# Stated bounds and separate signals for the two path walks of an alignment layer

## The edit

The register that a chase loads is declared to lie between 0 and S = 1024. Before, no bounds were declared, and each use of the register as an index (in the copy, and in the next load) came with a check on the chip, the `SEQ_ASSERT` of the rows. Both chases used to count up one semaphore, and VectorE waited for both before the membership of either batch; now each chase has its own semaphore, and the membership of a batch waits for that one.

```diff
-    chased = semaphore("chased")
+    chased = [semaphore(f"chased{i}") for i in range(2)]
...
                 def chase(eng, copy, b):
+                    def entry(table, l, col):
+
+                        return eng.value_load(table[l:l + 1, col]).with_bounds(min_val=0, max_val=S)
+
                     eng.wait_ge(table_made, at(table_made, 1))
                     copy(HC[:, b, L - 1:L], column[:, S:S + 1])
-                    e = eng.value_load(to_column[2][32 * b + TAIL - 1:32 * b + TAIL, S:S + 1])
+                    e = entry(to_column[2], 32 * b + TAIL - 1, slice(S, S + 1))
...
                         if l >= P:
-                            e = eng.value_load(to_column[2][32 * b + l - P:32 * b + l - P + 1, bass.ds(e, 1)])
+                            e = entry(to_column[2], 32 * b + l - P, bass.ds(e, 1))
                         elif l:
-                            e = eng.value_load(to_column[b][l:l + 1, bass.ds(e, 1)])
-                    ins.then_inc(chased, 1)
+                            e = entry(to_column[b], l, bass.ds(e, 1))
+                    ins.then_inc(chased[b], 1)
...
                         dve.wait_ge(member_made, at(member_made, 1))
-                        dve.wait_ge(chased, at(chased, 2))
                         for b in range(B):
+                            dve.wait_ge(chased[b], at(chased[b], 1))
                             members(b, (0, P), HC[:, b, 0:P], path[:, b * S:(b + 1) * S], True)
                             dve.wait_ge(member_made, at(member_made, 2 + b))
```

More of the change, by code:

```diff
@@ L2456, in alignment @@
                         *((x, 16 * 4) for x in dist_stored), *((x, 32) for x in skewed), *((x, 32) for x in signs_stored), (path_in, 16 * (3 + 6)),
-                        (signs_by_row[0], 16 * 8), (signs_by_row[1], 16 * 4), (sign_made, NSTEP // 8 + 1), (table_made, 3), (tail_chased, 2), (chased, 2), (member_made, 3),
+                        (signs_by_row[0], 16 * 8), (signs_by_row[1], 16 * 4), (sign_made, NSTEP // 8 + 1), (table_made, 3), (tail_chased, 2), *((x, 1) for x in chased), (member_made, 3),
                         (column_in, 16), (tail_cleared, 1), (row_free, 3 + NSTEP), (row_made, NSTEP), (x_used, NT))
```

## The program it belongs to

```python
def _align_one(small, large):
    D = _pairwise_euclidean(small, large)      # 154 x 1024
    R = _dtw_cost(D)       # R[i,j] = D[i,j] + min(R[i-1,j-1], R[i-1,j], R[i,j-1])
    i_idx, j_idx, valid = _backtrack(R, T_small, T_large)   # from the last corner, one cell at a time
    contrib = small[i_idx] * valid[:, None]
    return jnp.zeros((T_large, d)).at[j_idx].add(contrib)
...
x = x + jnp.tanh(g_xattn[2]) * vmap(_align_one)(ctx_1024, _layernorm(x))
x = x + jnp.tanh(g_ffn[2]) * _L2_ffn_ref(_layernorm(x), ...)
```

## Baseline

| what | value |
|---|---|
| median of 3 runs | 2771.23 us (2770.02 to 2774.86) |
| the profiled execution | 2768.5 us, span 2766.7 us |
| TensorE busy (matmul) | 1959.1 us, 71% |
| VectorE busy | 1172.8 us, 42% |
| ScalarE busy | 845.8 us, 31% |
| GpSimd busy | 709.2 us, 26% |
| the stretch of the two chases | about 1799 to 1925 us of the span |
| busy in 1799 to 1925 us: TensorE, VectorE, ScalarE, GpSimd | 0.00, 17.57, 29.27, 37.56 us |

### Its profile

One profiled execution on the slowest core, in us unless ns is written; L12 is line 12 of the kernel. 1 busy time (PEld: TensorE's weight loads), 2 busy tenths in 40 slices (PEclk: granted clock), 3 DMA queues, 4 the chain that ended last, 5 costly groups with the idle time before them and its releaser, 6 DMA issues. The chain is left out here.

```text
span 2766.7 us, 40380 instructions
## 1 busy us (share of the span) xinstructions
PE 1959.1 (71%) x12717; PEld 1407.8 (51%) x12717; DVE 1172.8 (42%) x3387; ACT 845.8 (31%) x2452; POOL 709.2 (26%) x1241
## 2 busy tenths in 40 slices
PE   4975899939994978888636750001499994997796
PEld 3324899934453534444526720000499992454696
DVE  3565111144664766666352259821411114465111
ACT  2531111111772346666300121121111111675131
POOL 0120222211550012222102337631022221453121
PEclk8986899977996989999858975555599996898698
DMA  4112999930001222121016622100399972000595
GB/s 145 27 35 77 348 325 326 325 104 0 13 14 39 74 72 48 43 44 29 21 59 228 228 83 44 22 6 1 129 362 323 329 261 87 7 14 20 208 347 201
DMA packets 245908, 350.48 MB, mean 127 GB/s; under 512 B 34199, under 2 KB 197432, under 8 KB 244949
## 3 DMA queue, kind: packets, MB, share of 16 engines
q1 hardware_dynamic: 226645, 311.05, 34.7%
q0 software_dynamic: 18784, 36.08, 3.8%
q10 hardware_dynamic: 320, 1.44, 0.3%
HBM read 290.25 MB, written 47.22 MB: 122 GB/s over the span
## 5 line engine op out<-in xcount | busy, mean ns | idle before, releaser
L1069 PEld LDWEIGHTS banks<-e_xt,w 128*128 128x128 f32 x3488 | 415.3, 195 | 7.2 <-issue 1.4
L1069 PE MATMUL banks<-e_xt,w 128*128 128x128 f32 x3488 | 416.0, 278 | 1.1 <-DMA w<-in_L_ffn_w_dram 1.1
L1082 PE MATMUL banks<-w,XN 128*128 128x256 f32 x1744 | 396.1, 379 | 0.0
L1082 PEld LDWEIGHTS banks<-w,XN 128*128 128x128 f32 x1744 | 322.2, 190 | 39.0
L1121 ACT ACTIVATE XN<-banks 128x512 f32<-128x512 f32 x180 | 107.5, 597 | 654.4 <-PE banks L1069 654.4
L1042 POOL DMA_INDIRECT expert_results<-XN,dest x121 | 119.1, 984 | 588.0 <-DVE XN L1160 480.8
L1902 DVE TENSOR_REDUCE s_part_max<-banks 128x1 f32<-128x512 f32 (+1 forms) x320 | 190.8, 634 | 103.3 <-PE banks L1838 58.0
L1038 POOL DMA_INDIRECT XN<-expert_rows,source x121 | 117.6, 972 | 388.1 <-POOLq L765 218.6
L1943 ACT ACTIVATE s_PT<-banks 128x512 f32<-128x512 f32 (+3 forms) x384 | 173.9, 491 | 122.6 <-PE banks L1861 103.6
L2314 PE MATMUL banks<-t_CRP,XT 128*128 128x256 bf16 x48 | 9.1, 316 | 270.2 <-DVE XT L2399 270.2
L1147 DVE COPY e_xt<-banks 128x128 f32<-128x128 f32 x194 | 47.4, 286 | 351.0 <-PE banks L1060 351.0
(11 more groups left out here) (426 smaller groups left out, 3590.8 us busy)
## 6 DMA issues: line engine op xcount, KB each, us to landing
w<-in_L_ffn_w_dram SPq DMA_DIRECT2D x156, 1024.0 KB, 7.7
w<-in_L_ffn_W_dram SPq DMA_DIRECT2D x38, 1024.0 KB, 9.1
w<-in_L_ffn_w_dram SPq DMA_DIRECT2D x48, 512.0 KB, 4.9
expert_rows<-XN SPq DMA_DIRECT2D x5, 2048.0 KB, 8.3
XN<-expert_results SPq DMA_DIRECT2D x16, 512.0 KB, 6.5
XT<-expert_results SPq DMA_DIRECT2D x12, 512.0 KB, 8.1
s_QS<-q_parts SPq DMA_DIRECT2D x96, 64.0 KB, 2.9
s_KS<-k_parts SPq DMA_DIRECT2D x96, 64.0 KB, 3.0
```

What stands on the lines that cost most here:

```text
L1069: ins = nc.tensor.matmul(ps[:, H_OUT + par * 2 + f // 4, f % 4 * P:(f % 4 + 1) * P], w1[:, u, k, f * P:(f + 1) * P], xt[:, par, k, :], sta ...
L1082: ins = nc.tensor.matmul(ps[:, Y_OUT[par], 0:D], hT[:, par, f, :], w2[:, u, f, :], start=(f == 0), stop=(f == fc - 1))
```

## Forecast, written ahead of the run

The prediction took GpSimd's serial walk to bound the alignment stage's end. About 21 us from the walk plus 3.7 us from the membership made 25 us: 2771 - 25 = 2746 us, range 2737 to 2757, faster 0.95.

## Measured

The kernel now needs 1.7% less time.

The changed kernel takes 2724.99 us (median of 4 runs, 2722.33 to 2733.12) against 2773.0 us before (4 runs): a ratio of 0.9833, 95% interval 0.9809 to 0.9857. So 1.7% of the time is gone, 46 us by the ratio and 48 by the medians. The forecast was 25 us, 2746 us with a range of 2737 to 2757.

A forecast was written before the change was run, and what follows sets the result against it.

The forecast's parts named there:

- the only work on the path: End of the alignment stage: nothing overlaps GpSimd's walk, so a nanosecond less per step is 153 nanoseconds less of the kernel.
- both asserts: Each step of GpSimd's walk: the change removes the two asserts, 18 ns each.
- about 28 ns of hand-over: Each step of the walk: about 28 ns between instructions; three instructions go, saving 84 ns more.
- batch 0's membership, 3.77 us: Stage end: it fits into the 6.1 us gap between the walks' ends, saving 3.7 us more.
- slower first matmuls: Rival after the walk: lower-clocked matmuls eat the 3.7 us, asserts are hidden; 2771 us (same, 0.04) or 2775 (slower, 0.01).
- The step that read the long register operation: Before the copy: the comparison waits for the loaded value; the address operation then does that waiting, so only 46 ns saved.
- The prediction's own sum for the walk: GpSimd's walk: 82 ns of instructions plus 84 ns of hand-overs, up to 166 ns a step, 25 us in all.
- fear that the comparison might stay: GpSimd's walk: if the comparison stays, 92 ns a step or 14 us are saved; about 21 us was taken.

## Looking back

### Why the prediction named the right place and half the size

**The cause.** The stage's end is set by GpSimd's walk over the path, a chain of 153 dependent steps, each of which loads a column number into a register and copies the column of that number. The change shortens each step from 0.80 to 0.52 us, because the comparison of the loaded number with its bounds and two asserts no longer run in it. Of the 48 us that the stage ends earlier, 44.0 us are this chain (125.0 to 81.0 us) and 3.8 us the membership of batch 0, which moved into the gap between the two walks' ends. With the bounds alone the walk took 81.1 us and the kernel 2730.39 us (ratio 0.9855, interval 0.9832 to 0.9878); with the separate signals alone the walk stayed at 125.0 us and the kernel took 2766.98 us (ratio 0.9982, interval 0.9971 to 0.9994).

One step on ScalarE, read from the traces in ns (start since the copy, and duration). The columns are the kernel before; the changed kernel with the check left in the copy's index alone; the changed kernel with the lower bound stated and the upper one still checked; and the changed kernel. An "assert" is the row `SEQ_ASSERT`, the "comparison" the fused register operation ahead of it (`FUSED_REGOPS`, or `ALU_OP` with one bound), the "address" the other `FUSED_REGOPS`.

```
                        checks in both   check in the copy   one bound checked   no check
COPY                      0  191           0  191              0  191             0  192
assert of the load's use 13   18           -                  13   18             -
address for the load     61   46          14   46             61   46            13   46
TENSOR_LOAD             136  284          89  284            136  287            88  288
comparison              449  152         402  152            451   38             -
assert of the copy's use 630  18         583   18            516   18             -
address for the copy    677   46         630   46            564   46           405   46
next COPY               765              718                 651                493
```

From the end of one sequencer instruction to the start of the next, the hand-over, are 29 ns nearly everywhere (136 + 284 = 420, next at 449; 18 ns at 630, next at 677); behind the address for the copy it is 55, in the kernel before and in the changed one. So the comparison cost 152 + 29 = 181 ns a step and each assert 18 + 29 = 47 ns; together 275 ns, and the step fell by 272 (765 to 493). The loads of the steps shown differ by 4 ns; between the median steps (765 and 490) the fall is 275.

GpSimd, whose walk ends last, has the same durations (in one step of the kernel before, an address of 46 ns and a comparison of 152, as in the row below) and hand-overs of mostly 30 to 33 ns. Its median step fell by 284 ns, from 803 to 519.

```profile
L2240 POOLq FUSED_REGOPS  x2: 46/99/152, 1890.7 to 1890.9; - x2
```

The three instructions that went had 152 + 18 + 18 = 188 ns of duration in the rows, and the step fell by 272 on ScalarE: three hand-overs of 29 ns are 87 more, 275 in all. In this chain a row's duration understates what the instruction costs by the hand-over behind it.

**What held.** The prediction took the walk for the only work on the path, so that a nanosecond a step is 153 in the time: 284 ns a step on GpSimd (0.80 to 0.52) times 152 are 43.2 us, of 44.0 measured. It let both asserts go at 18 ns each, and they went. It estimated about 28 ns of hand-over for each of the three instructions that go: it was 29 on ScalarE, and on GpSimd 32 (284 - 152 - 36 = 96 ns for three). It put batch 0's membership, 3.77 us, into the gap between the walks' ends, which stayed long enough (6.1 us before, 5.1 after): 3.76 us came. Its fear that slower first matmuls would eat these 3.7 us did not come true. The first ones are slower, in both kernels (three of 128x256 took 0.84 us at first and 0.49 later), but from GpSimd's last copy to the next layer the stage took 14.50 us before and 10.74 after.

**What failed.** The step that read the long register operation. The step has a register operation of 152 ns ahead of the copy. The prediction took it (rightly) for the comparison, but for a short one that waits for the loaded value, and let the address operation inherit that wait, so that only 46 ns were saved. The changed kernel shows the address operation at 46 ns right behind the load, 29 ns after its end, with no wait inherited. With the comparison turned to a value loaded a whole step earlier it took 152 ns all the same; with one bound left to check, at the same place behind the load and on the same value, it took 34 to 38. So the length belongs to the instruction and not to the wait, and the term was 152 ns a step, not 46: 106 x 153 = 16 us of the miss.

**What was rounded away.** The prediction's own sum for the walk gave 166 ns a step, 25 us, and then took 21 for fear that the comparison might stay: 4 us more. The whole forecast was 25 us with the membership. Adding the miss of the comparison (16), this (4), the hand-overs on GpSimd (12 ns a step, 2 us) and the pauses named next (0.9) gives 48 us, beside the 47.9 us by which the stage ends earlier and the 46 to 48 of the whole time. The low end of the range, 2737 us, allowed the walk 30 us at most.

**A small term that was not in the sum.** The walk has longer steps at regular distances; they are described at the end. GpSimd had 8 of them and has 5, each 0.28 to 0.32 us longer: 0.9 us of the 44.

### What to carry to other kernels

In a dependent chain of register loads like this one the sequencer's own instructions are the work, though the page counts none of them as busy: list the rows of one step in order, with their starts, and charge each its duration and the hand-over behind it. The cost of a checked index lay here in the comparison against both bounds (181 ns a step), much less in each assert (47 ns), so one checked use cost nearly what two did (117.2 us of walk beside 125.0, and 81.0 with none), and stating even one bound took 18 of 44 us off. Before taking a long instruction behind a load for a wait, look for another instruction that reads the same value as early: if that one is short, the length is not that wait. Here the address operation right behind the load, in the changed kernel, was that other instruction.

### What the runs showed of the hardware

- The comparison against both bounds, a `FUSED_REGOPS`, took 152 ns a step; the comparison against one bound, an `ALU_OP`, took a median of 38 ns on ScalarE's sequencer and 34 on GpSimd's. The `FUSED_REGOPS` of an address took 46 ns on both, in every run. Why the comparison against both bounds takes that long is open: the traces don't show which operations are fused in an instruction, and no run changes them alone.
- Each walk has a step that is about 0.28 us longer at a regular distance: every 32 steps with 4 instructions a step (no check), every 21 to 22 with 6 (check in the copy), every 18 to 19 with 7 (both checks). These are all about 128 instructions of the engine. Behind the start of each of these pauses, by 0.8 to 1.3 us, the trace has a packet of 8192 bytes on the DMA queue for instructions. In the stretch of the two walks there were 16 pauses and 17 such packets before (first row: packets, MB, share of 16 engines), and 10 and 11 after (second row). So the pauses and these packets go together; that the fetching of instructions causes the pauses is the author's guess, and no run tests it.

```profile
q14 instruction: 17, 0.14, 0.4%
```

```profile
q14 instruction: 11, 0.09, 0.3%
```

- In the changed kernel, while VectorE ran the scan of 2.29 us from 1876.95, one of GpSimd's tiny copies was held up: it started at 1877.27, took 1.95 us instead of 0.18 and ended with the scan; with the copies queued behind it, five fill 1877.27 to 1879.69. Such copies are in the kernel before too, beside the scans early in the walk (up to 2.09 us, first row; the second row is a scan beside which three copies fill 1802.18 to 1804.51, third row). New is the one near the end, since the membership of batch 0 now runs beside it. It is free here: GpSimd's sequencer went on while the copy was held (four loads of 284 to 296 ns between 1877.3 and 1879.2), the delayed copies of 0.18 us followed quickly, and the walk took 81.0 us with this overlap and 81.1 us without it. With the separate signals alone a copy of 1.92 us stands beside the scan near the walk's end too; with the bounds alone, where no scan runs there, the copies of the walk's last 9 us take 185 or 186 ns each. What in the scan stretches the copy is not shown.

```profile
L2240 POOL COPY t_CD<-XT x153: 178/183/2094, 1799.7 to 1924.5; 128x1 f32 x153
```

```profile
1802.00 2.29 DVE L2388 TENSOR_TENSOR_SCAN t_CD<-t_CD 128x1024 int32<-128x1024 f32 x1
```

```profile
1802.18 2.33 POOL L2240 COPY t_CD<-XT 128x1 f32 x3 [0.17 <-issue]
```
